# Transposes and Toeplitz casts of the next tile in two blocks instead of four, in a state-space and gated-MLP kernel

### Which function is being tuned?

```
u_m = u * mask;  kernel = _get_kernel(log_dt, C, log_A_real, A_imag, 512)      # 32 channels x 512 positions
y   = irfft(rfft(u_m, 1024) * rfft(kernel, 1024))[..., :512] + u_m * D
x   = x + y * mask
gate, up = lora_add(x @ W_gate.T, ...), lora_add(x @ W_up.T, ...)              # 512 -> 1376
x   = x + lora_add((silu(gate) * up) @ W_down.T, ...)                          # 1376 -> 512
```

### What was edited?

The table of the convolution's steps for four channels is written out, with U and T of channels 0 and 1 in block 3 and those of channels 2 and 3 in block 5. C and D keep their blocks.

```
-        self.ssm_at = {3 + k: [(s, k - 1) for s in "CD" if k > 0] + [(s, k) for s in "UT" if k < ht]
-                       for k in range(ht + 1)}
+        pairs = {3: "U0 U1 T0 T1", 4: "C0 D0", 5: "C1 D1 U2 U3 T2 T3", 6: "C2 D2", 7: "C3 D3"}
+        self.ssm_at = {fc: [(step[0], int(step[1])) for step in steps.split()] for fc, steps in pairs.items()} \
+            if ht == 4 else {3: [("U", 0), ("T", 0)], 4: [("C", 0), ("D", 0)]}
```

### Where does the old version spend its time?

How to read it: one execution, slowest core, us unless ns; L and a number is a source line. 1 busy time by engine, 2 the same in 40 slices (tenths; PEclk the granted TensorE clock), 3 DMA queues, 4 the chain that set the end, 5 groups by cost and what they waited for, 6 DMA issues and landing times.

```text
span 1069.8 us, 12980 instructions
## 1 busy us (share of the span) xinstructions
PE 1029.5 (96%) x4827; PEld 858.0 (80%) x4827; DVE 533.9 (50%) x725; ACT 418.8 (39%) x638; POOL 71.0 (7%) x61
## 2 busy tenths in 40 slices
PE   3688999999999999999999999999999999999998
PEld 3576888888888888888888888888888888888886
DVE  6877344464445444473445544374444645354333
ACT  4655333353235433353234533254332543244331
POOL 3600000010000100010000100001000100000000
PEclk9889999999999999999999999999999999999999
DMA  5921010020000200020100200001100201000001
GB/s 173 245 57 39 1 40 1 1 78 17 23 0 0 78 20 20 0 78 0 39 0 0 78 20 20 0 34 44 39 0 0 78 0 39 0 0 40 1 1 39
DMA packets 23172, 35.94 MB, mean 34 GB/s; under 512 B 4046, under 2 KB 11018, under 8 KB 22122
## 3 DMA queue, kind: packets, MB, share of 16 engines
q1 hardware_dynamic: 23146, 35.62, 11.0%
HBM read 27.14 MB, written 8.47 MB: 33 GB/s over the span
## 4 chain that ended last, share of the span: by engine, by line
PE 93%; DVE 2%; DMA 1%; ACT 1%; SPq 1%; issue 1%; ACTq 0%; DVEq 0%
PE ring L1255 17%; PE ring L1256 17%; PE ring L1254 17%; PE ring L1320 8%; PE down L1256 7%; PE down L1255 7%; PE down L1254 7%; PE td L1255 2%; PE td L1256 2%; PE td L1254 2%; PE ring L1284 1%; PE down L1375 1%; PE ring L1271 1%; DMA stage<-in_L_cond_W_gate 1%; PE down L1221 1%
## 5 line engine op out<-in xcount | busy, mean ns | idle before, releaser
L1254 PE MATMUL ring<-xT_hi,wgs_hi 128*128 128x512 f32 x704 | 277.2, 394 | 1.1 <-DVE silu L1074 0.6
L1255 PE MATMUL ring<-xT_lo,wgs_hi 128*128 128x512 f32 x704 | 274.2, 389 | 0.0
L1256 PE MATMUL ring<-xT_hi,wgs_lo 128*128 128x512 f32 x704 | 274.2, 389 | 0.0
L1074 DVE TENSOR_TENSOR silu<-silu,ring 128x512 f32<-128x512 f32 (+1 forms) x88 | 60.4, 687 | 260.8 <-PE ring L1320 256.0
L1254 PEld LDWEIGHTS ring<-xT_hi,wgs_hi 128*128 128x128 f32 x704 | 132.6, 188 | 29.0 <-DVE silu L1074 1.1
L1256 PEld LDWEIGHTS ring<-xT_hi,wgs_lo 128*128 128x128 f32 x704 | 132.1, 188 | 27.9
L670 ACT CAST act_hi<-silu 128x512 fp32r<-128x512 f32 (+1 forms) x88 | 54.6, 620 | 254.5 <-DVE silu L1074 254.5
L1255 PEld LDWEIGHTS ring<-xT_lo,wgs_hi 128*128 128x128 f32 x704 | 132.3, 188 | 26.7
L1254 PE MATMUL down<-wds_hi,act_hi 128*128 128x512 f32 (+1 forms) x352 | 137.6, 391 | 0.0
L1256 PE MATMUL down<-wds_hi,act_lo 128*128 128x512 f32 (+1 forms) x352 | 137.1, 390 | 0.0
L1255 PE MATMUL down<-wds_lo,act_hi 128*128 128x512 f32 (+1 forms) x352 | 137.1, 389 | 0.0
(11 more groups left out here) (183 smaller groups left out, 1171.3 us busy)
## 6 DMA issues: line engine op xcount, KB each, us to landing
toep<-kernel_rows SPq DMA_DIRECT2D x32, 256.0 KB, 3.6
x_in<-in_x SPq DMA_DIRECT2D x28, 256.0 KB, 3.3
out_x<-resid SPq DMA_DIRECT2D x7, 1024.0 KB, 4.5
stage<-in_L_cond_W_gate SPq DMA_DIRECT2D x10, 256.0 KB, 4.1
stage<-in_L_cond_W_up SPq DMA_DIRECT2D x10, 256.0 KB, 4.8
stage<-in_L_cond_W_down SPq DMA_DIRECT2D x10, 256.0 KB, 5.4
resid<-in_x SPq DMA_DIRECT2D x1, 1024.0 KB, 7.3
out_x<-resid SPq DMA_DIRECT2D x4, 256.0 KB, 2.2
```

Of the source, the lines that this page charges most:

```text
L1074: dve.tensor_tensor(silu, silu, self.bank(t, ("u", fc))[0:features(fc)[1], 0:tok], ALU.mult)\
L1254: pe.matmul(out, lh, rh, start=start, stop=False)
L1255: pe.matmul(out, lh, rl, start=False, stop=False)
L1256: return pe.matmul(out, ll, rh, start=False, stop=stop)
```

### How long did it take before?

| | |
|---|---|
| time, median of 3 runs | 1072.48 us (1072.23 to 1075.15) |
| profiled execution: time, span | 1071.59 us, 1069.8 us |
| TensorE matmul | 1029.5 us busy, 96% of the span |
| VectorE | 533.9 us, 50% |
| ScalarE | 418.8 us, 39% |
| GpSimd | 71.0 us, 7% |
| chain that ended last | TensorE 93% |
| x_in loads | 28 of 256 KB, 3.3 us from issue to landing |

### What was predicted before the run?

TensorE was taken to bound the kernel where the change acts, so any wait on it is paid in full. 1072.5 us plus 38 us of wait and 12 us of slow clock gave about 1122 us, range 1109 to 1136.

### Faster or slower?

The edit cost 5.0% of the run time.

| | before | changed |
|---|---|---|
| time, median of 6 runs | 1072.93 us (1072.23 to 1075.41) | 1127.45 us (1125.55 to 1130.56) |
| ratio to before | | 1.0505, 95% interval 1.0488 to 1.0523 |
| profiled execution: span | 1069.8 us | 1125.7 us |
| mean granted clock of TensorE | 0.987 | 0.969 |
| instructions | 12980 | 12980 |

The kernel is 5% slower, about 54 us, with the same instructions. The code lies two lines further down from the table on, so L1271 of before is L1273 here.

A forecast was written before the change was run, and what follows sets the result against it.

The forecast's parts named there:

- The wait: TensorE idle between channel 2's and channel 3's input transposes until channel 3's masked input is ready: 5.4 us a tile, 38 us.
- The clock: Behind each of seven gaps TensorE runs 3.4 us at half speed, losing 1.7 us of work, 12 us in all.
- its cases: Clock fall after each gap: none gives 0, the 3.4 us fall 12 us, the longer 6.8 us fall 24 us.
- channels 0 and 1 together would be harmless: Channel 1's input transpose moves one block forward at no cost, its input being free since the tile before.
- The other side of the forecast, 1071 us: Channel 3's masked input is in time; two fewer transpose-to-product returns per tile save 0.09 us each; faster 0.02, same 0.03.

### Why the prediction held, and which term was too small

**The main cause.** TensorE, which bounds the kernel, now stands idle 5.4 to 5.8 us in each of seven tiles, 38.5 us in all, because the transpose of channel 3's input was moved ahead of the point where that input can exist. The input buffer has two slots; channel 3 uses channel 1's slot, which is free only when channel 1's result has been masked and x added (D1). With the input given four slots, GpSimd's mask product for channel 3 freed from waiting for D1, and the changed order kept, the kernel took 1074.67 us, ratio 1.0003 (0.9986 to 1.0020) to before, and TensorE's wait was gone. With only channel 3's steps put back it took 1074.31 us, ratio 1.0001 (0.9985 to 1.0018). So the two together show that the loss hangs on this one wait with the slow clock behind it, and that all else in the order costs no more than about 2 us.

**The wait.** The prediction put it at 5.4 us a tile, 38 us, by adding up the chain in the trace of before: end of D1's addition, issue of the load, start of the mask product, its end. Measured: 38.5 us. The chain could be read there although it cost nothing then, because each of its steps was on the timeline, under a block of gate and up products. In one tile of the changed kernel it reads: D1 ends at 285.14 us, load issued at 285.31 us, mask product 288.16 to 289.43 us, transpose at 289.56 us. The Trainium skill's page "DMA: Bandwidth & Descriptors" (Rules for kernel authors) advises to issue a DMA early, compute, and wait for it late. The trace agrees: the load's 2.7 us were hidden as long as a block of products stood between D1 and the transpose, and are paid since it was taken away.

**The clock.** The prediction added 1.7 us of lost work for each gap, 12 us, taken from the shorter of two falls of the clock seen in the preparation (3.4 and 6.8 us long). This term was too small. In the 8 us behind the seven gaps the granted clock was 0.82, 0.65, 0.78, 0.64, 0.78, 0.63 and 0.78, so 1.4 to 3.0 us were lost behind each, 15.4 us in all. The falls themselves were the longer kind: counted with the part that lies inside the gap, 6.8 to 6.9 us at the lower level in six of the seven tiles and 3.5 us in the first (rows in the last section). The prediction gave no reason for the shorter one; it came near only because 1.0 to 3.4 us of each long fall lay inside the gap, where TensorE had nothing to do, and that overlap was in none of its cases. So how near it came is in part luck. With 23 useless products filling each gap, the transpose nearly as late as ever, the kernel took 1113.54 us, ratio 1.0370 against 1.0505, with the clock at 1.00 behind the gap: 14.5 us, give or take 3 us, come in the main from the idleness itself. The Trainium skill's page "TensorE: Matmul & The Clock Gate" (Terms) puts the price of throttled time at that time multiplied by the share of the pulses withheld. At half clock that is half; the products behind a gap come near it, starting 0.43 us apart instead of 0.23 us, 0.20 of 0.43 us lost.

**The sum.** Forecast 1122 us, in a range of 1109 to 1136 us; measured 1127.45 us. Of the 5.4 us between, 3.4 us are the clock and half a microsecond the wait. The remaining 1.5 us can't be assigned. Two things of that size stand in the traces: the preparation, which the change doesn't touch, put the changed kernel's profiled execution 1.2 us later at the first transpose in the first tile (128.5 instead of 127.3 us), and with four slots, where nothing waits, the changed order takes 0.2 us more a tile.

**The rest of the order.** That channels 0 and 1 together would be harmless held (ratio 1.0001 with that alone). The other side of the forecast, 1071 us, rested on a small gain from fewer returns from transposes to products, put at 0.09 us each, which is 1.3 us in seven tiles. The traces don't show this gain. From the first transpose of the first tile to that of the seventh, six tiles, it takes 740.8 us before, 740.9 us with channels 0 and 1 alone paired, and 742.0 us with both pairs and four slots. So the longer product behind a transpose was no price that pairing saves; what the 0.2 us a tile come from was not tried.

### What carries over to other kernels?

Before moving a step ahead on the engine that bounds the kernel, follow its input back to the buffer slot and ask who reads that slot last; the chain from that reader to the step can be added up in the old trace even where it costs nothing. A step that is brought forward past the last reader of its slot needs a slot of its own: here the pair of channels 0 and 1 was free with two slots, and that of channels 2 and 3 cost 5% with two and at most about 2 us with four. Three were not tried. Count an idle gap on TensorE with the slow stretch behind it, by the granted clock and the count of matmuls there, since busy time doesn't show it.

### What did the runs show of the hardware?

Gaps of nearly the same length (5.4 to 5.8 us) were followed by slow stretches of different length. From the second gap on they alternate: 0.65, 0.78, 0.64, 0.78, 0.63, 0.78 as mean granted clock of 8 us, which is about 5.6 to 5.9 us and 3.5 us at 1.2 GHz. The clock had already fallen before TensorE went on, as the first four gaps of the changed kernel show (from the end of U2 to the start of U3; PEclk third from the end). The other three, of 5.46, 5.38 and 5.60 us, have 0.70, 0.91 and 0.70.

```profile
153.35:159.11 5.76, 0.00 (x1) 0.01 (x1) 1.56 (x3) 0.59 (x1) 1.27 (x1) 0.95 0.32 91
284.14:289.56 5.42, 0.01 (x2) 0.01 (x1) 1.56 (x3) 0.59 (x1) 1.27 (x1) 0.88 0.33 97
415.84:421.24 5.40, 0.00 (x2) 0.01 (x1) 1.56 (x3) 0.59 (x1) 1.27 (x1) 0.69 0.33 97
546.66:552.17 5.51, 0.01 (x2) 0.01 (x1) 1.56 (x3) 0.59 (x1) 1.27 (x1) 0.90 0.29 95
```

A clock of 0.88 over 5.42 us is 1.3 us at 1.2 GHz, one of 0.69 over 5.40 us is 3.3 us. Added to the slow stretch behind the same gap this gives 6.8 to 6.9 us in each of the last six, and 3.5 us in the first. So these six falls were equally long. They differ in how much of them lay inside the gap (1.0 to 3.4 us), where the lower level costs nothing, and the part behind the gap is what is paid. What sets the moment of the fall, and why the first one was half as long, was not tried.
